# Retention and mixture-of-experts layer on one core: blocks of 16, 18, 12, 12 and 6 tiles, x1 and the shared sums kept in DRAM, orders laid out anew

**Profile.** How to read it: one execution, slowest core, us unless ns; L and a number is a source line. 1 busy time by engine, 2 the same in 40 slices (tenths; PEclk the granted TensorE clock), 3 DMA queues, 4 the chain that set the end, 5 groups by cost and what they waited for, 6 DMA issues and landing times.

```text
span 1239.7 us, 29850 instructions
## 1 busy us (share of the span) xinstructions
PE 1117.5 (90%) x10048; PEld 1016.2 (82%) x10048; DVE 902.0 (73%) x2422; ACT 609.3 (49%) x1752; POOL 600.4 (48%) x620
## 2 busy tenths in 40 slices
PE   5999989998999989999799998999899999997860
PEld 4798879997889968998789978899698988896750
DVE  4877857576798758877588767887589776786564
ACT  5645535554455545555355554455355554443430
POOL 2444462238443474526643275633854346546426
PEclk9999979999999999999899999999999998999995
DMA  8500132213233242312333223331333222235543
GB/s 278 206 22 19 40 98 69 70 48 129 81 103 99 74 128 70 120 57 95 99 99 99 65 99 94 113 107 57 116 90 98 79 65 83 63 90 190 175 145 102
DMA packets 87328, 121.86 MB, mean 98 GB/s; under 512 B 9360, under 2 KB 72848, under 8 KB 87056
## 3 DMA queue, kind: packets, MB, share of 16 engines
q1 hardware_dynamic: 74896, 86.38, 21.7%
q0 software_dynamic: 12288, 33.57, 8.8%
HBM read 70.63 MB, written 55.57 MB: 102 GB/s over the span
## 4 chain that ended last, share of the span: by engine, by line
PE 34%; POOL 13%; issue 8%; DVE 6%; DMA 1%; ACT 1%; POOLq 0%; DVEq 0%; ACTq 0%
PE R L603 22%; POOL xg L887 5%; POOL back L899 4%; PE S L663 3%; PE R L728 1%; PE S L603 1%; POOL rms L931 1%; PE R L636 1%; DVE base L1218 1%; PE R L698 1%; PE S L646 1%; POOL qk_w L925 1%; PE R L679 1%; DMA back<-yg,slots 1%; PE R L691 1%
## 5 line engine op out<-in xcount | busy, mean ns | idle before, releaser
L899 POOL DMA_INDIRECT back<-yg,slots x128 | 127.2, 994 | 96.5 <-issue 51.2
L603 PE MATMUL R<-watt_h,x_h 128*128 128x512 f32 x384 | 137.4, 439 | 30.4 <-POOL x_l L916 29.2
L931 POOL TENSOR_TENSOR rms<-meansq,minus_half 128x8 f32<-128x8 f32 x64 | 107.2, 1675 | 116.5 <-DVE meansq L1080 116.2
L887 POOL DMA_INDIRECT xg<-x,slots x128 | 129.3, 1010 | 39.6 <-issue 33.4
L794 ACT ACTIVATE v<-R,cst 128x64 f32<-128x64 f32 x512 | 112.1, 332 | 46.9 <-PE R L603 46.4
L663 PE MATMUL S<-v,scores 128*128 128x65 f32 x1024 | 128.8, 281 | 1.1 <-DVE scores L1121 1.1
L663 PEld LDWEIGHTS S<-v,scores 128*128 128x128 f32 x1024 | 126.4, 201 | 2.0 <-issue 1.3
L603 PE MATMUL R<-watt_h,x_l 128*128 128x512 f32 x384 | 122.8, 401 | 0.0
L603 PE MATMUL R<-watt_l,x_h 128*128 128x512 f32 x384 | 122.0, 399 | 0.0
L925 POOL TENSOR_TENSOR qk_w<-qk_raw,cst 128x512 f32<-128x512 f32 x64 | 82.2, 1285 | 69.5 <-ACT qk_raw L785 64.8
L916 POOL TENSOR_TENSOR x_l<-xraw,x_h 128x256 fp32r<-128x256 f32 x64 | 48.2, 753 | 139.3 <-ACT x_h L773 139.1
(11 more groups left out here) (188 smaller groups left out, 3229.0 us busy)
## 6 DMA issues: line engine op xcount, KB each, us to landing
xr<-xg SPq DMA_DIRECT2D x88, 256.0 KB, 2.9
yg<-ry SPq DMA_DIRECT2D x88, 256.0 KB
xraw<-xT SPq DMA_DIRECT2D x32, 256.0 KB, 2.6
xres<-x SPq DMA_DIRECT2D x32, 256.0 KB, 3.2
out<-base SPq DMA_DIRECT2D x32, 256.0 KB, 2.2
xg<-x SPq DMA_DIRECT2D x8, 768.0 KB, 7.3
base<-w_ffn SPq DMA_DIRECT2D x10, 384.0 KB, 4.0
xg<-x,slots POOLq DMA_INDIRECT x128
```

Source lines behind the costliest of these rows:

```text
L603: last = pe.matmul(o, lhsT, rhs, start=(k == 0), stop=(k == len(pairs) - 1))
L887: pool.indirect_dma_start(xg[b.r % 2], bass.IndirectOffsetOnAxis(ap=slots[:, b.r % LISTS, t - b.at, i:i + 1], axis=0), x1[:, t % X1_RING, ...
L899: pool.indirect_dma_start(back[:, t % GATHERS, i, :], None, yg[b.r % 2][0:b.tiles * P, :], bass.IndirectOffsetOnAxis(ap=slots[:, b.r % LIS ...
L931: pool.tensor_tensor(rms[:, :], meansq[:, :], minus_half[:, :], ALU.pow).then_inc(rms_sb, 1)
```

**Old kernel.**

| | us |
|---|---|
| median of 3 runs (lowest to highest) | 1248.77 (1239.82 to 1249.41) |
| the profiled execution, its own time | 1241.46 |
| span of the profiled execution | 1239.7 |

**Task.**

```python
def layer(x):                                             # x: [8, 1024, 256], float32
    qr, kr = rotate(x @ wq), rotate(x @ wk * 32 ** -0.5)  # 8 heads of 32
    qk = einsum("bhik,bhjk->bhij", qr, kr) * decay_mask
    qk = qk / clip(abs(qk.sum(-1, keepdims=True)), 1.0, None)
    o = einsum("bhij,bhjd->bihd", qk, heads(x @ wv))      # 8 heads of 64
    o = o * rsqrt(mean(o * o, -1) + 1e-5)
    x1 = layernorm(x + (silu(x @ wg) * o) @ wo)

    logits = x1 @ router_w + router_b                     # 8 routed experts
    gates = softmax(all but the two largest logits set to -inf)
    expert = lambda w1, w3, w2: (silu(x1 @ w1) * (x1 @ w3)) @ w2      # 256 -> 128 -> 256
    routed = sum(gates[:, e] * expert(*routed_w[e]) for e in range(8))
    shared = sum(expert(*shared_w[e]) for e in range(2))
    return layernorm(x1 + routed + shared)
```

**Change tried.** The blocks have 16, 18, 12, 12 and 6 tiles. `x1` keeps a ring of 8 tiles in SBUF; each tile is also stored to DRAM (`x1_d`) and loaded again into a ring of 4 (`x1_back`), from which GpSimd scatters. The shared sums keep a ring of 6; each two tiles are stored to DRAM (`base_d`) and loaded into `total`, a ring of 6, where the weighted sum and the last layer norm are formed. The weights are staged in `xr`, `ry` and `back` in place of `base`. The fill that writes both `xg` buffers once, so that rows no token takes hold finite values, covers 5632 rows for each buffer (3072 before), in transfers of 512 rows, of which two may be under way, and each buffer has its own semaphore. VectorE's step that places a block becomes three (place, slot rows, table), and its combining step goes by one tile where it went by two. Due times, and with them the orders of all engines, are new.

```diff
-BLOCKS = [8] * 8
+BLOCKS = [16, 18, 12, 12, 6]
-SCANPAD = 4
+SCANPAD = 1 << (MAXNT - 1).bit_length() - 1
...
-FILLS = 8
-FILL_ROWS = 2 * ROWS // FILLS
-X1_RING, BASE_RING, GATHERS, LISTS = 12, 20, 3, 3
+FILL_ROWS = 512
+FILLS = -(-ROWS // FILL_ROWS)
+X1_RING, SCAT_RING, BASE_RING, SUM_RING, GATHERS, LISTS = 8, 4, 6, 6, 3, 3
...
-DUE = {"XS": -1.8, "QK": -2.1, "V": -0.1, "G": 0, "ROT": -0.4, ...}
-LANDING, SIGNAL, PATIENCE, PAIR_PACE, RUSH = 2.6, 0.1, 0.1, 0.8, 0.65
+DUE = {"XS": -4.15, "QK": -9.2, "V": -1.8, "G": -1.5, "ROT": -2.8, ...}
+LANDING, SIGNAL, PATIENCE, PAIR_PACE, RUSH, RUSHED = 2.6, 0.1, 0.02, 1.05, 0.91, 2
...
-        at = lambda part: t - RUSH * max(0, t - NT + BLOCK[-1].nt) + DUE[part]
+        at = lambda part: t - RUSH * max(0, t - NT + RUSHED) + DUE[part]
...
-            at = lambda part: b.end + DUE[part] + (n - first) * PAIR_PACE * b.nt / b.pairs
+            at = lambda part: b.end + DUE[part] + (n - first) * PAIR_PACE * span(b) / b.pairs
...
+def span(b):
+    return BLOCK[b.r + 1].nt if b.r + 1 < NB else b.nt
...
+        x1_d = nc.dram_tensor("x1_d", (NT, P, D), f32, kind="Internal").ap()
+        base_d = nc.dram_tensor("base_d", (NT // 2, P, 2, D), f32, kind="Internal").ap()
...
-        stage = [base[:, 8 + 4 * i:12 + 4 * i, :].rearrange("p t d -> p (t d)") for i in range(3)]
+        stage = [a.rearrange("p t j d -> p (t j d)") for a in (xr[:, :, :, :], ry[:, :, :, :], back[:, 0:2, :, :])]
...
+                elif part == "X1S":
+                    sp.wait_ge(x1_sb, t + 1)
+                    sp.dma_start(x1_d[t], x1[:, t % X1_RING, :]).then_inc(s_x1[t % X1_RING], 16)
+                elif part == "XI":
+                    sp.wait_ge(s_x1[t % X1_RING], 16 * (t // X1_RING + 1))
+                    if t >= SCAT_RING:
+                        sp.wait_ge(s_scat[t % SCAT_RING], 32 * (t // SCAT_RING))
+                    sp.dma_start(x1_back[:, t % SCAT_RING, :], x1_d[t]).then_inc(s_x1_back[t % SCAT_RING], 16)
+                elif part == "BS":
+                    sp.wait_ge(base_sb, t + 1)
+                    sp.dma_start(base_d[t], base[:, ring(2 * t, BASE_RING), :]).then_inc(s_base[t % (BASE_RING // 2)], 16)
+                elif part == "BL":
+                    sp.wait_ge(s_base[t % (BASE_RING // 2)], 16 * (t // (BASE_RING // 2) + 1))
+                    if t >= SUM_RING // 2:
+                        sp.wait_ge(s_out[t % (SUM_RING // 2)], 16 * (t // (SUM_RING // 2)))
+                    sp.dma_start(total[:, ring(2 * t, SUM_RING), :], base_d[t]).then_inc(s_total[t % (SUM_RING // 2)], 16)
...
+                pool.wait_ge(s_x1_back[t % SCAT_RING], 16 * (t // SCAT_RING + 1))
                 for i in range(2):
                     pool.indirect_dma_start(xg[b.r % 2], bass.IndirectOffsetOnAxis(ap=slots[:, b.r % LISTS, t - b.at, i:i + 1], axis=0),
-                                            x1[:, t % X1_RING, :], None).then_inc(s_scat[b.r % 2], 16)
+                                            x1_back[:, t % SCAT_RING, :], None).then_inc(s_scat[t % SCAT_RING], 16)
...
                 elif part == "X1":
                     dve.wait_ge(rstd_sb, t + 1)
                     if t >= X1_RING:
-                        old = BLOCK_OF_TILE[t - X1_RING]
-                        dve.wait_ge(s_scat[old.r % 2], 32 * sum(a.nt for a in BLOCK[old.r % 2:old.r + 1:2]))
+                        dve.wait_ge(s_x1[t % X1_RING], 16 * (t // X1_RING))
+                        dve.wait_ge(base_sb, (t - X1_RING) // 2 + 1)
+                        dve.wait_ge(x1T_ps, t - X1_RING + 1)
...
                 elif part == "ROUTE2":
                     place(BLOCK[t])
+                elif part == "SLOTS":
+                    slot_rows(BLOCK[t])
+                elif part == "TABLE":
+                    table(BLOCK[t])
```

More of the change, by code:

```diff
@@ L84 @@
 }
[L86 to L88 removed]
+DUE = {"XS": -4.15, "QK": -9.2, "V": -1.8, "G": -1.5, "ROT": -2.8, "QKT": -3.8, "SCORES": -1.05, "OUT": -1.2, "STATE": -5.7, "NORM": -5.8, "YT": -2.25, "WO": -2.3, "X1": 0.35, "X1T": -6.85,
+       "LOGITS": 0.2, "ROUTE1": 0.35, "ROUTE2": -5.15, "ROUTE3": 4.7, "SCAT": 1.9, "SH": 3.95, "SW": 8.45, "RT": 3.35, "RH": 4.1, "RU": 0.2, "RW": 2.45, "GATH": 7.3, "COMB": 5.35, "FIN": -0.45,
+       "SLOTS": 3.8, "TABLE": 3.9}
+LANDING, SIGNAL, PATIENCE, PAIR_PACE, RUSH, RUSHED = 2.6, 0.1, 0.02, 1.05, 0.91, 2
 class Step:
     def __init__(self, engine, part, t, due, after):
[L93 removed]
+        self.engine, self.part, self.t, self.due, self.after = engine, part, t, round(due, 4), after
         self.weight = WEIGHT[engine].get(part, 0.06)
@@ L112, in all_steps @@
     step("sync", "ROUTER", 0, -1.6)
-    for i in range(FILLS):
-        step("sync", "FILL", i, 1.5 + 6.0 * i / FILLS, ("sync", "FILL", i - 1, 3.5), ("vector", "WEIGHT", FIRST_PARTS + 1))
+    for i in range(2 * FILLS):
+        step("sync", "FILL", i, 1.5 + 6.0 * i / FILLS, ("sync", "FILL", i - 2, 3.5), ("vector", "WEIGHT", FIRST_PARTS + 1))
     for h in range(NT // 2):
@@ L155, in all_steps @@
         step("gpsimd", "WO", t, at("WO"), ("vector", "WO", t), ("vector", "X1", t - 1))
-        gone = BLOCK_OF_TILE[t - X1_RING].end - 1 if t >= X1_RING else -1
-        step("vector", "X1", t, at("X1"), ("gpsimd", "WO", t), ("gpsimd", "SCAT", gone, LANDING))
+        step("vector", "X1", t, at("X1"), ("gpsimd", "WO", t), ("sync", "X1S", t - X1_RING, LANDING),
+             ("vector", "SW", (t - X1_RING) // 2), ("tensor", "X1T", t - X1_RING))
+        step("sync", "X1S", t, at("X1"), ("vector", "X1", t))
         step("tensor", "X1T", t, at("X1T"), ("vector", "X1", t), ("tensor", "LOGITS", t - 1), ("tensor", "SH", (t - 4) // 2 * 2 + 1))
@@ L163, in all_steps @@
         step("vector", "LOGITS", t, at("LOGITS"), ("tensor", "LOGITS", t), ("vector", "WEIGH", b.r - 1))
-        step("gpsimd", "SCAT", t, ended(b) + DUE["SCAT"] + 0.25 * (t - b.at), ("vector", "ROUTE2", b.r), ("sync", "FILL", FILLS - 1, 6.0),
+        due = ended(b) + DUE["SCAT"] + 0.25 * (t - b.at)
+        step("sync", "XI", t, due - 1.5, ("sync", "X1S", t, LANDING), ("gpsimd", "SCAT", t - SCAT_RING, LANDING))
+        step("gpsimd", "SCAT", t, due, ("sync", "XI", t, LANDING), ("vector", "SLOTS", b.r),
+             ("sync", "FILL", FILLS * min(b.r + 1, 2) - 1, 6.0),
              ("sync", "LD", BLOCK[b.r - 2].pair0 + BLOCK[b.r - 2].pairs - 1 if b.r >= 2 else -1, LANDING))
@@ L170, in all_steps @@
         step("tensor", "ROUTE1", b.r, at("ROUTE1"), ("vector", "ROUTE1", b.r))
-        step("vector", "ROUTE2", b.r, at("ROUTE2"), ("tensor", "ROUTE1", b.r), ("gpsimd", "GATH", old.end - 1 if old else -1, LANDING),
-             ("tensor", "RH", old.pair0 + old.pairs - 1 if old else -1))
-        step("vector", "ROUTE3", b.r, at("ROUTE3"), ("vector", "ROUTE2", b.r))
+        step("vector", "ROUTE2", b.r, at("ROUTE2"), ("tensor", "ROUTE1", b.r), ("vector", "TABLE", b.r - 1), ("vector", "WEIGH", b.r - 1))
+        step("vector", "SLOTS", b.r, at("SLOTS"), ("vector", "ROUTE2", b.r), ("gpsimd", "GATH", old.end - 1 if old else -1, LANDING))
+        step("vector", "TABLE", b.r, at("TABLE"), ("vector", "SLOTS", b.r), ("tensor", "RH", old.pair0 + old.pairs - 1 if old else -1))
+        step("vector", "ROUTE3", b.r, at("ROUTE3"), ("vector", "SLOTS", b.r))
         step("scalar", "ROUTE3", b.r, at("ROUTE3"), ("vector", "ROUTE3", b.r))
-        step("vector", "WEIGH", b.r, at("ROUTE3"), ("scalar", "ROUTE3", b.r), ("vector", "COMB", old.end // 2 - 1 if old else -1))
+        step("vector", "WEIGH", b.r, at("ROUTE3"), ("scalar", "ROUTE3", b.r), ("vector", "COMB", old.end - 1 if old else -1))
         first, last = b.pair0, b.pair0 + b.pairs - 1
         for n in range(first, last + 1):
-            at = lambda part: b.end + DUE[part] + (n - first) * PAIR_PACE * b.nt / b.pairs
+            at = lambda part: b.end + DUE[part] + (n - first) * PAIR_PACE * span(b) / b.pairs
             before = BLOCK[b.r - 2] if b.r >= 2 else None
-            step("sync", "LD", n, at("RT") - 0.8, ("gpsimd", "SCAT", b.end - 1, LANDING), ("tensor", "RT", n - 2))
-            step("tensor", "RT", n, at("RT"), ("sync", "LD", n, LANDING), ("tensor", "RH", n - 2), ("vector", "ROUTE2", b.r),
+            step("sync", "LD", n, at("RT") - 0.8, ("vector", "WEIGHT", FIRST_PARTS + NE - 1), ("gpsimd", "SCAT", b.end - 1, LANDING), ("tensor", "RT", n - 2))
+            step("tensor", "RT", n, at("RT"), ("sync", "LD", n, LANDING), ("tensor", "RH", n - 2), ("vector", "TABLE", b.r),
                  ("vector", "WEIGHT", FIRST_PARTS + NE - 1))
@@ L194, in all_steps @@
         for t in range(b.at, b.end):
-            due = b.end + b.nt * PAIR_PACE + 0.8 * (t - b.at)
+            due = b.end + span(b) * PAIR_PACE + 0.8 * (t - b.at)
             step("gpsimd", "GATH", t, due + DUE["GATH"], ("sync", "RW", last, LANDING), ("sync", "RW", last - 1, LANDING),
-                 ("vector", "COMB", (t - GATHERS) // 2))
+                 ("vector", "COMB", t - GATHERS))
     for j in range(NT // 2):
```

(115 more changed lines are left out.)

6 lines of the change are left out of this document (2 added, 4 removed).

**Outcome.** New time over old: 0.9497, so faster.

The kernel after takes 1183.66 us in the median of 4 runs (1181.56 to 1185.17); the kernel before took 1247.78 us beside it (4 runs). The ratio is 0.9497, with a 95% interval of 0.9453 to 0.9541. The profiled execution has a span of 1183.4 us, where before had 1239.7.

The account below looks back on a forecast made before the run. The prediction took TensorE to bound the kernel nearly everywhere. From 1245 us it took 30 for list tiles and 10 for the drain, and added 5 for blocked issues: near 1209 us, range 1180 to 1238.

Parts of the forecast that it names:

- fewer list tiles: On TensorE's path: 163 list tiles run where 184 did; the 21 fewer, at 1.45 us a tile, save 30 us.
- a shorter drain: At the end: last block of 6 tiles, not 8, has fewer scatters, gathers and pairs; some 10 us beyond the work counted.
- issues held up by the new transfers: In SyncE's one in-order queue: new transfers, with the larger fill and tighter rings of x1 and sums, cost 5 us.

Follow-up runs that it names:

- run 163: Not a run's label but a verb and a count: the five larger blocks run 163 list tiles; the kernel after, which has them, took 1183.66 us.
- run 184: Not a run's label but a verb and a count: eight blocks of 8 run 184 list tiles; put back alone in the kernel after, 1214.48 us.

**Why the prediction was right in its direction and short in its size.**

The prediction was 1209 us, from 1245 - 30 (fewer list tiles) - 10 (a shorter drain) + 5 (issues held up by the new transfers), which is 1210. Measured are 1183.66 us, 3.7 us inside the low end of its range of 1180 to 1238. What the sum names carries about half of the gain; that the rest still fell within the range was luck, since nothing in the forecast stands for it.

The main cause of the measured gain is twofold, and the halves are of like size. The larger blocks run 163 list tiles where eight blocks of 8 run 184: with the blocks of 8 put back alone the kernel took 1214.48 us, 30.8 us more. And the new orders, the finer steps of VectorE and the rings that the copies in DRAM free early shorten the time that TensorE waits: with blocks of 8 the three together took 1214.48 us where the kernel before took 1241.15 beside it, 26.7 us less. The two don't simply add: with the old due times put back alone the kernel took 1243.02 us, so that without the orders the larger blocks gained nothing either.

By the traces TensorE's idle time fell by 13.1 us between 62 us and the last projection of retention (48.2 to 35.1 us), by 10.2 us from there to the end, and not at all in the first 62 us.

- *TensorE is the bound, and 21 list tiles at 1.45 us, or 30 us, leave its path.* Right. With 21 tiles of padding added to the five blocks the kernel took 38.4 us more, 31.6 us of that as TensorE's busy time; with blocks of 8 it took 30.8 us more. It holds only with the new orders: with the old ones, going from blocks of 8 to the five moved the time from 1241.79 to 1243.02 us, as TensorE's busy time fell by 18.3 us and its idle time rose by 13.0.
- *The drain is some 10 us shorter beyond that work, since the last block has 6 tiles where it had 8.* Right in size, by luck, and wrong in its reason. From the last projection of retention to the end TensorE was idle for 56.4 us before and for 46.2 after. The stretch in four kernels with the copies and finer steps (stretch, length, TensorE's busy time, clock, DMA share and GB/s): old due times with blocks of 8 and with the five, then new due times with blocks of 8 and with the five:

```profile
1086.10:1242.10 156.00, 101.41 (x784) 0.84 0.55 170
1070.00:1236.80 166.80, 111.06 (x833) 0.87 0.63 191
1066.20:1211.10 144.90, 98.07 (x759) 0.85 0.57 176
1028.30:1183.40 155.10, 108.92 (x864) 0.88 0.67 207
```

  The idle time is 54.6 and 55.7 us with the old due times and 46.8 and 46.2 us with the new. The orders shorten it by 8 to 10 us; the block sizes, the smaller last block among them, move it by about 1 us, up or down.
- *The new transfers and the tighter rings cost 5 us.* Not seen in the whole time. With the old due times, blocks of 8, the copies and the finer steps the kernel took 1241.79 us against 1242.14 for the one before, a ratio of 0.9990 (0.9955 to 1.0024). With the new due times, adding the copies took the time from 1229.68 to 1214.48 us. A loss of about this size is there at the start: the first scatter of a block of 8 came at 151.1 us with the copies against 146.4 in the kernel before, and with the new due times at 151.5 against 145.2; later gains cover it. In the sum the copies were a burden on a queue; what they also do, by the code, is to free x1 before its block is scattered and the sums before they are combined.
- *What failed is what the sum left out:* it had no term for the orders and for VectorE's finer steps. It took TensorE's idle time in the middle, 7.5 us of 124 with routed work, as given. That idle time has a cause that an order can move: GpSimd issues a block's scatters and gathers in rows, each about 0.96 us and 0.30 us of gap, and retention's short steps stand behind them. In the kernel before TensorE waits longest in the middle for the lower part of a tile of x (`x_l`): five times about 3 us, 14.7 us together, each time with gathers ahead of it. In the first, ScalarE had the upper part of a tile of x at 305.10 us, and GpSimd took up the lower part at 309.28, 4.18 us later, behind four gathers:

```profile
304.48 0.99 POOL L899 DMA_INDIRECT back<-yg,slots  x1 [0.30 <-issue]
...
308.31 0.95 POOL L899 DMA_INDIRECT back<-yg,slots  x1 [0.30 <-issue]
309.28 0.73 POOL L916 TENSOR_TENSOR x_l<-xraw,x_h 128x256 fp32r<-128x256 f32 x1
```

```profile
310.15 1.19 PE L603 MATMUL R<-watt_h,x_h 128*128 128x512 f32 x2 [2.95 <-POOL x_l L916]
```

  In the kernel after, waits for `x_l` in the middle are 8.7 us together, the longest 2.0. With the old due times put back and a block of 16 it was scatters: the layer norm's 0.58 us on GpSimd came 6.06 us after its input was there, behind five of ten scatters in a row, and TensorE waited 5.37 us for x1.
- The new due times alone, in the kernel before, took 1253.23 us against 1241.15: they made it slower by 1%. With the finer steps too it was 1229.68 us. So this term could not have been had by costing the parts one by one, but that idle time behind GpSimd's rows of transfers was to be had could be seen.

What stays open: which of the due times does it; whether the split of the placing step or that of the combining step counts more, as they were tried together; how the 15.2 us of the copies fall to x1 and to the sums; and whether blocks of 8 with due times laid out for them would come nearer to the five, as the new ones were tried there unchanged.

**What to carry to other kernels.**

Where each group is padded to whole tiles for the worst case, the padding is paid once per batch of groups, so fewer and larger batches cut work on the bounding engine; here 21 of 184 tiles were worth 31 to 38 us. A queue that runs in order makes long bursts, such as the 36 scatters of a block of 18, a wait for all short steps behind them, so larger batches call for new orders at once; without them the gain here was zero (1241.79 against 1243.02 us). A parameter of an order can be worth nothing until buffers and step sizes leave it room, and so changes of this kind are tried together and then taken away one at a time.

**What the runs showed of the hardware.**

A wait of TensorE can cost twice, as idle time and as a lower clock behind it. The kernel after, with its due times and with the old ones put back, runs the same 9784 matmuls, yet TensorE's busy time was 1084.5 us with the first and 1106.3 with the second, and the mean granted clock 0.969 and 0.953. The clock shows two levels here, 1.0 (2.4 GHz) and 0.5 (1.2 GHz). The stretches at the lower level, first with the new due times and then with the old, and TensorE's busy time in them (us):

```profile
sum 73.70, PE 43.21; mean PE 3.93
```

```profile
sum 115.48, PE 74.52; mean PE 4.38
```

So with the old due times TensorE worked 31.3 us more at the lower clock. If that work takes twice as long there, some 16 us of the 21.8 us of busy time are the clock's, an estimate; the rest is open. One place shows the lower clock at work: with the old due times TensorE waited 5.37 us for x1, and from 270 to 285 us the granted clock was 0.55, almost all at 1.2 GHz. Sixteen matmuls of the same form took 1.97 us before the wait and 3.65 us behind it:

```profile
258.60 1.97 PE L700 MATMUL S<-v,scores 128*128 128x65 f32 x16
...
276.81 3.65 PE L700 MATMUL S<-v,scores 128*128 128x65 f32 x16
```

The Trainium skill, "TensorE: Matmul & The Clock Gate", section "Terms", puts the penalty at about the throttled time times the share of pulses left out. By that the 41.8 us more at the lower level would cost 20.9 us, near the 21.8 us measured. But 10.5 of the 41.8 us fell where TensorE was idle and a lower clock costs nothing, so the closeness doesn't show the rule: counted over busy time alone it is the 16 us above.

A busy share doesn't tell how much work got done. In the first 62 us TensorE was busy for 44.50 us in the kernel before and for 44.40 us in the kernel after, but got through 329 matmuls instead of 378:

```profile
0.00:62.00 62.00, 44.50 (x378) 0.94 0.69 242
0.00:62.00 62.00, 44.40 (x329) 0.89 0.76 272
```

In the second half of this stretch the DMA engines of the kernel after are at a share of 0.97:

```profile
31.00:62.00 31.00, 27.10 (x211) 23.19 (x211) 23.36 (x51) 15.83 (x44) 10.80 (x9) 0.78 0.97 360
```

The clock is not the reason, or not alone: with blocks of 8 put back it was 331 matmuls at 0.94. Whether it is the larger fill, the stores of x1 or the other staging of the weights was not parted.
